# One two-scalar VectorE operation per 128 edges in place of two broadcast operations per group, in a message stage

### What is the reference?

```python
h_rel = jnp.einsum('ni,roi->rno', x, W_rel)
msg = h_rel[edge_type, src]
seg = edge_type * N + dst
agg = jax.ops.segment_sum(msg, seg, num_segments=R * N).reshape(R, N, d_out)
cnt = jnp.maximum(cnt, 1.0)              # cnt: edges of each (relation, destination)
out = out + jnp.sum(agg / cnt, axis=0)
```

### Which lines change?

`hot` of a group was made by a comparison of the iota with the broadcast destinations, 128 x 250 elements, and, after a semaphore wait for that, a multiplication of the result by the broadcast weights, in place. Now each half of a group (128 edges, 128 x 125 elements) is made by one `tensor_scalar` that takes the destination and the weight of a partition as its two scalars. The wait between the operations and its semaphore are gone.

```diff
-                with Stage("edges_in", "index_ready", "hot_ready", "sums_ready", "banks_free", "dve_chain") as (
-                        block, edges_in, index_ready, hot_ready, sums_ready, banks_free, dve_chain):
+                with Stage("edges_in", "index_ready", "hot_ready", "sums_ready", "banks_free") as (
+                        block, edges_in, index_ready, hot_ready, sums_ready, banks_free):
...
-                        link = chain(dve, dve_chain, n)
                         dve.wait_ge(sums_ready, n + 1)
-                        ed = edges[:, bass.ds(GJ * n, GJ), :]
                         dve.tensor_copy(index[:, s, :], ei[:, bass.ds(GJ * n, GJ), word]).then_inc(index_ready, 1)
-                        link(dve.tensor_tensor(
-                            hot[:, s], iota_tile[:].rearrange("p (o n) -> p o n", o=1).to_broadcast([128, GJ, TP]),
-                            ed[:, :, F_DST:F_DST + 1].to_broadcast([128, GJ, TP]), ALU.is_equal))
-                        if weight_word is None:
-                            w = count_weight[:, bass.ds(GJ * n, GJ)].rearrange("p (j o) -> p j o", o=1)
-                        else:
-                            w = ed[:, :, weight_word:weight_word + 1]
-                        dve.tensor_tensor(hot[:, s], hot[:, s], w.to_broadcast([128, GJ, TP]), ALU.mult).then_inc(hot_ready, 1)
+                        for j in range(GJ):
+                            w = (count_weight[:, bass.ds(GJ * n + j, 1)] if weight_word is None else
+                                 edges[:, bass.ds(GJ * n + j, 1), weight_word:weight_word + 1].rearrange("p o w -> p (o w)"))
+                            last = dve.tensor_scalar(hot[:, s, j, :], iota_tile[:],
+                                                     edges[:, bass.ds(GJ * n + j, 1), F_DST:F_DST + 1].rearrange("p o w -> p (o w)"),
+                                                     w, ALU.is_equal, ALU.mult)
+                        last.then_inc(hot_ready, 1)
```

### Where does the old version spend its time?

How to read it: one execution, slowest core, us unless ns; L and a number is a source line. 1 busy time by engine, 2 the same in 40 slices (tenths; PEclk the granted TensorE clock), 3 DMA queues, 4 the chain that set the end, 5 groups by cost and what they waited for, 6 DMA issues and landing times.

```text
span 4440.7 us, 47449 instructions
## 1 busy us (share of the span) xinstructions
PE 3251.6 (73%) x15176; PEld 1863.0 (42%) x15176; DVE 2173.6 (49%) x3713; ACT 1279.3 (29%) x2651; POOL 1566.3 (35%) x1444
## 2 busy tenths in 40 slices
PE   1856997698860468779888877768744789659994
PEld 1533543354440235545454422224522465436662
DVE  6389988734447153345420165552453212536663
ACT  1301875401110213223212200005111331427772
POOL 1068004477777167773025077750010000020002
PEclk9955995598875779879988899998877898869997
DMA  2000001111112411000136377761031000036664
GB/s 72 1 6 1 1 1 57 52 46 22 23 23 51 140 40 29 20 20 29 38 116 207 135 205 205 205 163 38 10 105 57 5 29 5 0 103 227 225 217 147
DMA packets 189280, 341.73 MB, mean 77 GB/s; under 512 B 48389, under 2 KB 68857, under 8 KB 188743
## 3 DMA queue, kind: packets, MB, share of 16 engines
q1 hardware_dynamic: 99015, 183.61, 12.2%
q0 software_dynamic: 73632, 124.17, 10.8%
q10 hardware_dynamic: 16480, 31.95, 2.0%
HBM read 270.43 MB, written 68.76 MB: 76 GB/s over the span
## 4 chain that ended last, share of the span: by engine, by line
PE 46%; POOL 15%; DVE 11%; DMA 10%; issue 8%; ACT 5%; SPq 2%; DVEq 2%; ACTq 1%; POOLq 0%; PEldq 0%; PEld 0%
PE ps L330 16%; PE ps L339 9%; POOL edge_table L772 8%; PE ps L1321 5%; DMA gathered<-rel_table,index_stage 4%; PE ps L2634 4%; DMA rel_table<-rel_out 3%; POOL pair_hot L1191 2%; PE ps L2137 2%; PE ps L1381 2%; PE ps L2357 1%; DVE stats L552 1%; POOL kind_hot L1194 1%; PE ps L326 1%; PE ps L1446 1%
## 5 line engine op out<-in xcount | busy, mean ns | idle before, releaser
L330 PE MATMUL ps<-weights_split,xT 128*125 128x512 f16 (+1 forms) x2280 | 509.7, 384 | 46.1 <-ACT rel_out L2150 32.6
L772 POOL DMA_INDIRECT edge_table<-record_stage,slot_stage x320 | 401.5, 1255 | 121.9 <-issue 86.3
L2137 PE MATMUL ps<-gathered,weighted_hot 128*125 128x512 f32 x672 | 330.2, 615 | 123.5 <-DMA gathered<-rel_table,index_stage 112.0
L330 PEld LDWEIGHTS ps<-weights_split,xT 128*125 128x125 f16 x2280 | 312.7, 142 | 231.2 <-issue 47.0
L2085 POOL DMA_INDIRECT gathered<-rel_table,index_stage x336 | 327.4, 974 | 211.9 <-DVE index_stage L2094 148.5
L980 POOL DMA_INDIRECT count_stage<-count_table,row_stage x336 | 338.8, 1008 | 126.4 <-issue 92.8
L148 DVE TENSOR_TENSOR weights_split<-weights_in,weights_split 128x2048 f16<-128x2048 f32 (+1 forms) x55 | 124.7, 2279 | 350.1 <-ACT weights_split L135 350.1
L339 PE MATMUL ps<-xT,weights_split 128*128 128x417 f16 (+1 forms) x1296 | 242.3, 350 | 27.3 <-DVEq L269 12.5
L2137 PEld LDWEIGHTS ps<-gathered,weighted_hot 128*125 128x125 f32 x672 | 113.6, 188 | 339.9 <-DVE weighted_hot L2102 164.9
L1321 PE MATMUL ps<-chunk_hot,lane_field 125*128 125x416 f16 x1280 | 229.3, 342 | 18.2 <-DVE lane_field L1293 18.2
L2542 POOL DMA_INDIRECT rel_table<-xn,place x20 | 23.9, 1193 | 619.3 <-DVEq L269 613.5
(11 more groups left out here) (526 smaller groups left out, 5880.4 us busy)
## 6 DMA issues: line engine op xcount, KB each, us to landing
weights_in<-in_L_ffn_we SPq DMA_DIRECT2D x68, 1024.0 KB, 5.6
rel_table<-rel_out ACTq DMA_DIRECT2D x80, 250.0 KB
weight_sums<-weight_rows SPq DMA_DIRECT2D x10, 1220.7 KB
weight_parts<-weight_sums POOLq DMA_DIRECT2D x10, 1220.7 KB
weights_in<-in_L_ffn_W SPq DMA_DIRECT2D x18, 512.0 KB, 4.6
group_rows<-rel_table SPq DMA_DIRECT2D x17, 512.0 KB, 5.9
pick_table<-group_out ACTq DMA_DIRECT2D x17, 512.0 KB, 5.5
weights_in<-in_L_ffn_experts SPq DMA_DIRECT2D x8, 1024.0 KB, 5.6
```

The lines of the kernel that those rows point to most:

```text
L330: last = pe.matmul(dst, srcT[:, a, k, tile_of(t)], w[:, b, k, :], start=start, stop=stop and k == k_blocks - 1 and a == 1)
L772: pool.indirect_dma_start(edge_table, bass.IndirectOffsetOnAxis(ap=slot_stage[:, b, j:j + 1], axis=0), record_stage[:, b, j, :], None).the ...
L2137: last = pe.matmul(bank(s), hot[:, s, j, :], got[:, s, j, :], start=j == 0, stop=j == GJ - 1)
```

### How long did it take before?

| what | before |
| --- | --- |
| median of 3 runs | 4441.99 us |
| the profiled execution's own time, its span | 4442.47 us, 4440.7 us |
| message stage, start of the first gather to start of the last | 2542.8 to 2971.4 us |
| in 2541 to 2985 us: busy PE, DVE, POOL | 330.25, 255.79, 327.42 us |
| in the same stretch: granted TensorE clock, share of DMA | 0.99, 0.71 |

### Faster or slower?

New time over old: 0.9979, so close to no change.

The changed kernel takes 4431.34 us in the median (4421.46 to 4439.3, 20 runs), the kernel before 4440.76 us (4430.03 to 4455.7, 20 runs). The ratio is 0.9979, with a 95% interval from 0.9972 to 0.9987: about 9 us faster, with bounds of 6 and 12 us. The profiled execution took 4425.73 us, its span is 4424.0 us; it is among the quick ones of its kernel, so the difference of the two spans (16.7 us) says less than the medians.

What follows compares the result with a forecast made beforehand. GpSimd's gathers were taken to bound the message stage: 336 x (0.974 + 0.30) us is 428 us. Gather lengthening was put at 8 us; half of it, 4 us, off the kernel gave 4438 us, range 4426 to 4456 us.

Steps and rivals of the forecast that it cites:

- the lengthening goes altogether: Message stage: gathers are no longer stretched by VectorE's one-hot operations at all, giving 4434 us; no chance given.
- GpSimd's gathers (indirect DMAs that it issues) set the pace of the message stage: Message stage: 336 gathers of 0.974 us, each followed by 0.30 us, make 428 us, which is the stage.
- VectorE's saved time is worth nothing by itself: Message stage: VectorE runs several groups ahead, so none of the 46 us less VectorE work lies on the path.
- 46 were forecast: One-hot making on VectorE: 0.27 us less work for each of 168 groups, 46 us in all.
- I take half of it, 4 us off: Message stage: of 8 us of gather lengthening over 336 gathers, half goes, giving 4438 us.
- The undisturbed gather: GpSimd in the message stage: a gather left alone takes 0.95 us, against 1.07 us when started during the comparison.
- Fewer gathers should start under one: Message stage: VectorE's one-hot operations get shorter, so fewer gathers should start during one; basis for 4 us off.
- The way to the slower side: Message stage: two gapless operations both hold GpSimd off, one gather per group stretched 0.12 us more: plus 20 us, 4462 us.

### Why was the prediction right, and where its size was off?

The forecast was 4438 us, 4 us less than a median of 4441.99 us from three runs of the kernel before, with 17 chances in 100 of a gain above 0.2%. Measured were 4431.34 us, inside the range of 4426 to 4456 us, and 0.21% less than the 4440.76 us of the kernel before in 20 runs. The case it named without a chance, that the lengthening goes altogether (4434 us), came nearer than the forecast itself.

- **That GpSimd's gathers (indirect DMAs that it issues) set the pace of the message stage held.** 336 gathers with 0.30 us between them fill it, and in all kernels tried the stage changed by what GpSimd's busy time changed. After the change: 8.0 us less busy, 8.1 us less from the first to the last gather.
- **That VectorE's saved time is worth nothing by itself held.** VectorE's busy time fell by 2173.6 - 2133.2 = 40.4 us over the kernel (46 were forecast; the two new operations of a group take 0.60 us together, not 0.56). Leaving out the multiplication alone, which saves VectorE more, shortened the stage by only 2.2 us in the trace. An added VectorE operation of 0.67 us per group that reads PSUM left the stage at 420.0 us.
- **The step that failed in size: "I take half of it, 4 us off".** The mechanism was named, gathers that start while a one-hot operation runs are lengthened, but the share was a guess. Two terms were mis-sized. The undisturbed gather was taken as 0.95 us; with no one-hots made in the loop the mean is 0.946, so 336 x (0.974 - 0.946) = 9.4 us were to be had, not 8. And the change removed 8.0 of these, not half: 1.5 to 1.7 us are left.
- **Why most and not half.** "Fewer gathers should start under one" was wrong: 134 of 336 did before and 135 after. What fell is what each one loses: 9.3 us in sum before, 1.8 us after. Under an old operation (0.41 us) a gather that starts with r us of it left is lengthened by r - 0.13 us, up to 0.25 us. A new operation (0.345 us) could by that rule cost 0.19 us. It cost at most 0.06 us under the first of a pair and 0.10 us under the second, save for the first gather of the stage (1.10 us), because it begins to hold later: a gather that started 0.03 to 0.14 us behind the start of a pair took 0.95 us (the second of the stage 0.99), where one that started so far behind an old operation took 1.09 to 1.20 us. By the old rule the gathers of the changed kernel would have lost 7.4 to 9.5 us (an estimate from their measured starts), so the shorter time of the operations alone explains little of the gain.
- **The way to the slower side, two operations without a pause holding GpSimd for both, did not happen.** A gather that starts under the first is let in between the two: with 0.43 us of the pair left, one was lengthened by 0.05 us, and those that started 0.22 to 0.35 us behind the start of a pair not at all.

**The main cause of the measured gain is a weaker hold of VectorE on GpSimd.** VectorE's one-hot operations hold up a gather that starts under them. The new ones hold it up for less, mostly because they let in a gather that starts in their first 0.14 us, and in small part because they are shorter: the mean gather fell from 974 to 951 ns, 8 us of the 9 measured (interval 6 to 12). Three comparisons show that the hold, and not VectorE's work, sets the time. One added operation of 0.67 us per group made the kernel slower than before (4451.92 against 4441.81 us, ratio 1.0025, interval 1.0010 to 1.0041) when it read two tensors of SBUF; an equally long one that read PSUM left it faster than before (4436.19 us, ratio 0.9985, interval 0.9975 to 0.9994). One added operation of 0.42 us with a single SBUF input brought the mean gather back to 974 ns and the kernel to 4442.04 us against 4439.59. Cutting the old operations in halves of 0.28 us, with more VectorE work in all, gave 4433.47 us (ratio 0.9984, interval 0.9975 to 0.9994), but shortened the stage by only 3.5 us where the change took 8.1 us off it.

The Trainium skill tells of such a hold under "SBUF — State Buffer", section "Who interferes with whom": VectorE and GpSimd share one pair of SBUF ports, a VectorE operation in a mode that uses both ports contends with GpSimd, one with two SBUF inputs contends with a GpSimd instruction that reads SBUF, and one that reads PSUM does not enter such a mode (the latter in "VectorE: DVE Perf Modes", section "Why PSUM operands drop a tier"). The traces agree on who is held off: a gather that started with 0.47 us left of the added operation with two SBUF inputs took 1.29 us, one that started with 0.51 us left of the PSUM one 0.95 us. They differ on how long: the page says that whoever comes first has the pair for the whole instruction, while a comparison that gave way to a gather started at the same moment finished at most 0.06 us late (467 ns against a median of 412), not after the gather's 0.95 us.

**What stays open.** Why the new operations begin to hold later. It is not that they are short: the halved operations with two tensor inputs, as many elements each, held a gather up from 0.03 to 0.04 us behind their start. Nor is it the kind `tensor_scalar`: one of 500 elements with a constant did so from 0.04 us on. What is left is that they read two scalars per partition or do two steps, comparison and multiplication, in one; no run varied these. Open is also the time of the kernel without the multiplication by the weights: its stage is 2.2 us shorter in the trace, its time 4 to 13 us shorter. One trace per kernel doesn't say whether its stage varies between executions by that much, or whether the other data of the later stages did it; its trace shows nothing won there.

### What carries over to other kernels?

Where GpSimd issues gathers back to back and sets the pace, look at each gather's time against what VectorE runs as it starts: its idle time is blind to this loss, since a gather that is held off counts as busy. Let the VectorE operations beside it read PSUM; or, where the work allows it, try one operation with two scalars per partition in place of two with broadcast tensors; or keep them short, as cutting one in two helps even if it costs VectorE more (3.5 us of the stage here). And size such a term from the matched pairs of the timeline, start against what is left of the other's operation, rather than from a mean, for the old operation and for the new one each.

### What did the runs show of the hardware that was not expected?

- Only the start of a gather is sensitive. For operations with two SBUF inputs, or with one and a constant, it is lengthened by r - 0.13 us where a single operation has r us left (0.35 us left of a tensor_scalar of 500 elements: 1.18 us; 0.47 left of a tensor_tensor: 1.29 us), and an operation of 0.46 us that began 0.74 us into a gather didn't lengthen it (0.95 us). In the kernel before, 55 gathers that started under no one-hot operation had one begin 0.15 to 0.90 us behind their start, and none took over 0.96 us. It looks as if a gather needs what VectorE holds only about 0.13 us after its start, perhaps to read its indices; that reading was not tested.
- The two-scalar `tensor_scalar` of 128 x 125 elements begins to hold only 0.14 us behind its start: 38 gathers started 0.03 to 0.14 us behind the first of a pair, and 37 of them took 0.94 to 0.95 us; the operation ended up to 0.05 us late instead. From 0.14 us on the gather is held up, by at most 0.06 us.
- The sums, with one input from PSUM and one from SBUF (0.69 us), don't hold GpSimd off: in the kernel with the halved operations 46 gathers started well inside one of them, and none took over 0.95 us.
- A tensor_scalar of 128 x 500 fp32 elements took 0.42 us from SBUF and one of 125 x 500 from PSUM 0.67, as long as a tensor_tensor of 128 x 500. The fast one holds GpSimd off and the slow one from PSUM doesn't. Measured by the stage, the slower operation is the cheaper one: 420.0 against 428.3 us.
- A short tensor_scalar with two per-partition scalars from SBUF is dear: 0.345 us for 125 elements (0.60 for two in a row), against 0.42 us for 500 with a constant.
